# Attention: scores directly behind the probabilities product, output tiles in another order, part of the placing on ScalarE's queue

**Profiler page.** How to read it: one execution, slowest core, us unless ns; L and a number is a source line. 1 busy time by engine, 2 the same in 40 slices (tenths; PEclk the granted TensorE clock), 3 DMA queues, 4 the chain that set the end, 5 groups by cost and what they waited for, 6 DMA issues and landing times.

```text
span 1133.2 us, 24909 instructions
## 1 busy us (share of the span) xinstructions
PE 1085.6 (96%) x8096; PEld 902.0 (80%) x8096; DVE 689.6 (61%) x1119; ACT 456.1 (40%) x902; POOL 271.3 (24%) x414
## 2 busy tenths in 40 slices
PE   5999986899999999999999999999999998999998
PEld 5888876687788888788888888887888776777877
DVE  2455544666667666676765767656676675455554
ACT  4888763333333333233333333333333334233442
POOL 2212102422222222223322222322222323122220
PEclk9999988899999999999999999999999999999999
DMA  7777722223232232321323122232322326256654
GB/s 205 222 212 236 229 69 64 78 63 92 54 95 83 54 99 65 95 79 53 95 63 100 53 85 83 65 99 54 95 83 54 100 50 193 114 153 176 189 171 144
DMA packets 91340, 123.70 MB, mean 109 GB/s; under 512 B 26907, under 2 KB 44962, under 8 KB 91174
## 3 DMA queue, kind: packets, MB, share of 16 engines
q1 hardware_dynamic: 81766, 105.66, 32.5%
q10 hardware_dynamic: 9536, 17.57, 5.0%
HBM read 64.44 MB, written 25.17 MB: 79 GB/s over the span
## 4 chain that ended last, share of the span: by engine, by line
PE 74%; SPq 4%; DVE 2%; DMA 2%; issue 2%; POOL 1%; ACT 1%; DVEq 0%; POOLq 0%; ACTq 0%
PE o_ps L1198 11%; PE o_ps L1200 10%; PE o_ps L1199 10%; PE s_ps L1166 5%; PE bank L1146 5%; PE bank L1148 5%; PE bank L1147 5%; PE bank L1149 5%; PE bank L1150 5%; PE bank L1183 3%; PE s_ps L684 3%; SPq L1030 2%; PE s_ps L685 2%; PE s_ps L686 2%; PE bank L659 1%
## 5 line engine op out<-in xcount | busy, mean ns | idle before, releaser
L1401 POOL TENSOR_TENSOR rot<-rot_a,rot_b 128x512 f32<-128x512 f32 x128 | 193.1, 1519 | 581.8 <-DVE rot_b L1458 581.8
L1198 PE MATMUL o_ps<-n_hi,c_hi 128*128 128x512 f32 x512 | 210.2, 411 | 4.0 <-DVE c_lo L1498 4.0
L1200 PE MATMUL o_ps<-n_hi,c_lo 128*128 128x512 f32 x512 | 203.4, 397 | 0.0
L1199 PE MATMUL o_ps<-n_lo,c_hi 128*128 128x512 f32 x512 | 203.1, 397 | 0.0
L1498 DVE TENSOR_TENSOR c_lo<-bank,c_hi 128x1024 fp32r<-128x1024 f32 x64 | 78.3, 1224 | 151.3 <-ACT c_hi L1345 151.3
L1146 PE MATMUL bank<-q_split,w_hi 128*128 128x256 f32 x512 | 146.4, 286 | 3.0 <-PEq L69 3.0
L1148 PE MATMUL bank<-q_split,w_hi 128*128 128x256 f32 x512 | 146.1, 285 | 0.0
L1147 PE MATMUL bank<-q_split,w_lo 128*128 128x256 f32 x512 | 146.1, 285 | 0.0
L1149 PE MATMUL bank<-q_split,w 128*128 128x256 f32 x512 | 145.9, 285 | 0.0
L1150 PE MATMUL bank<-q_split,w 128*128 128x256 f32 x512 | 145.8, 285 | 0.0
L1198 PEld LDWEIGHTS o_ps<-n_hi,c_hi 128*128 128x128 f32 x512 | 96.9, 189 | 49.1 <-issue 30.6
(11 more groups left out here) (168 smaller groups left out, 1889.6 us busy)
## 6 DMA issues: line engine op xcount, KB each, us to landing
heads<-rot SPq DMA_DIRECT2D x512, 64.0 KB, 2.0
x_in<-in_x SPq DMA_DIRECT2D x16, 512.0 KB, 6.1
wo<-in_L_attn_w_o SPq DMA_DIRECT2D x8, 1024.0 KB, 5.5
x_res<-in_x SPq DMA_DIRECT2D x16, 512.0 KB, 4.2
s_x<-x_out SPq DMA_DIRECT2D x16, 512.0 KB, 3.2
out<-heads ACTq DMA_DIRECT2D x32, 256.0 KB, 3.4
rot<-s_x ACTq DMA_DIRECT2D x28, 256.0 KB, 3.2
n_lo<-s_lora_bf SPq DMA_DIRECT2D x100, 64.0 KB, 2.8
```

The costliest lines, as they stand in the source:

```text
L1198: pe.matmul(o_ps[:, tl, :], c_hi[:, j, toks], w["n_hi"][:, n, :], start=(n == 0), stop=False)
L1199: pe.matmul(o_ps[:, tl, :], c_hi[:, j, toks], w["n_lo"][:, n, :], start=False, stop=False)
L1200: mm = pe.matmul(o_ps[:, tl, :], c_lo[:, j, toks], w["n_hi"][:, n, :], start=False, stop=(n == 15))
L1401: nc.gpsimd.tensor_tensor(rot[:, :, g, :], rot_a[g % 2][:, :, :], rot_b[g % 2][:, :, :], ALU.add).then_inc(rope_added, 1)
```

**Starting point.**

| | before |
|---|---|
| time, median of 3 (lowest to highest) | 1134.96 us (1134.03 to 1136.49) |
| time of the profiled execution | 1135.3 us |
| its span | 1133.2 us |
| TensorE matmul busy | 1085.6 us, 96% |
| VectorE busy | 689.6 us, 61% |
| ScalarE busy | 456.1 us, 40% |
| GpSimd busy | 271.3 us, 24% |
| granted TensorE clock, mean | 0.988 of full |
| chain that ended last: TensorE | 74% |
| chain that ended last: queue of the sync engine | 4% |

**Computes.**

```python
h = einsum('bct,bcd->bdt', x, cond_weights[itok_B_0_15])
q = (rmsnorm(h @ w_qa, g_qa) @ w_qb)                # 32 heads, 128 nope + 64 rope features
kv = h @ w_kva; k_c, k_rope = kv[..., :64], kv[..., 64:]
k_nope, v = split(rmsnorm(k_c, g_kva) @ w_kvb)
q_rope, k_rope = rope(q_rope), rope(k_rope)          # a * cos + rotate_half(a) * sin
attn = softmax(([q_nope, q_rope] @ [k_nope, k_rope].T) * 192 ** -0.5)
x = x + (attn @ v) @ w_o
x = x + ffn(adapter_layer(x))                        # weights picked by slot; 4-bit weights dequantised
```

**Modification.**

- On TensorE, `scores` comes directly behind `weigh`; before, 12 output matmuls stood between each `weigh` and the following `scores`, and 12 behind the scores. Now a whole tile of output products (24) stands ahead of `weigh`, and a whole tile behind the scores.
- In `output`, all products of `c_hi` come first and those of `c_lo` last, with the wait for `c_lo` between them.
- Of the 16 transfers of a half that place rotated queries, five of the second eight are issued by ScalarE instead of the sync engine.
- The addition of the fourth group (`g == 3`) is done by VectorE, directly behind the products that it adds, instead of GpSimd.
- In the last chunk, the dequantising steps and the unpacking stand at other places of VectorE's order, and `spread_groups` at other places of TensorE's.

```diff
--- before.py
+++ after.py
@@ -1026,6 +1026,8 @@
                         sp.wait_ge(scored, u)
                     for h in range(4):
                         for x in range(2):
+                            if g == 2 and 2 * h + x > 2:
+                                continue
                             row = (64 if h % 2 == 0 else 0) + HR * x
                             sp.dma_start(heads[row:row + HR, h, g:g + 2, :], rot[HR * h:HR * h + HR, x, g:g + 2, :])\
                                 .then_inc(rope_placed, 16)
@@ -1191,12 +1193,13 @@
                     if hf == 0 and not first:
                         pe.wait_ge(x_added, 2 * c - 1 + tl)
                     pe.wait_ge(c_hi_done, 2 * u + tl + 1)
-                    pe.wait_ge(c_lo_done, 2 * u + tl + 1)
                 toks = slice(tl * P, (tl + 1) * P)
-                for j in pairs:
-                    n = 8 * hf + 2 * (j % 4) + j // 4
+                rows = {j: 8 * hf + 2 * (j % 4) + j // 4 for j in pairs}
+                for j, n in rows.items():
                     pe.matmul(o_ps[:, tl, :], c_hi[:, j, toks], w["n_hi"][:, n, :], start=(n == 0), stop=False)
                     pe.matmul(o_ps[:, tl, :], c_hi[:, j, toks], w["n_lo"][:, n, :], start=False, stop=False)
+                pe.wait_ge(c_lo_done, 2 * u + tl + 1)
+                for j, n in rows.items():
                     mm = pe.matmul(o_ps[:, tl, :], c_lo[:, j, toks], w["n_hi"][:, n, :], start=False, stop=(n == 15))
                 if pairs[-1] == HH // 2 - 1:
                     mm.then_inc(out_done, 1)
@@ -1208,9 +1211,8 @@
             scores(0, 0, True)
             queries(0, 1, True)
             weigh(0, 0, False)
-            output(0, 0, 0, early, True)
             scores(0, 1, False)
-            output(0, 0, 0, late, True)
+            output(0, 0, 0, every, True)
 
             def spread_groups(j):
 
@@ -1267,33 +1269,30 @@
                     mm = pe.matmul(dst, w_lo[:, j, k::4], wf[:, j, :], start=False, stop=(j == 3))
                 mm.then_inc(c_mul, 1)
 
+            def tile_behind_queries(c, hf, first, spreads):
+
+                if spreads:
+                    spread_groups(spreads[0])
+                output(c, hf, 1, early, first)
+                if spreads:
+                    spread_groups(spreads[1])
+                output(c, hf, 1, late, first)
+
             def chunk(c, first, last=False):
                 queries(c, 0, False)
-                if last:
-                    spread_groups(0)
-                output(c - 1, 0, 1, early, first)
+                tile_behind_queries(c - 1, 0, first, (0, 1) if last else None)
                 weigh(c - 1, 1, False)
-                output(c - 1, 0, 1, late, first)
-                if last:
-                    spread_groups(1)
-                output(c - 1, 1, 0, early, first)
                 if last:
                     pe.wait_ge(half_done, 2)
                 scores(c, 0, False)
-                output(c - 1, 1, 0, late, first)
+                output(c - 1, 1, 0, every, first)
                 queries(c, 1, False)
-                if last:
-                    spread_groups(2)
-                output(c - 1, 1, 1, early, first)
+                tile_behind_queries(c - 1, 1, first, (2, 3) if last else None)
                 weigh(c, 0, False)
-                output(c - 1, 1, 1, late, first)
-                if last:
-                    spread_groups(3)
-                output(c, 0, 0, early, False)
                 if last:
                     pe.wait_ge(half_done, 4)
                 scores(c, 1, False)
-                output(c, 0, 0, late, False)
+                output(c, 0, 0, every, False)
 
             chunk(1, True)
             with pe.Fori(2, NC - 1) as c:
@@ -1331,6 +1330,17 @@
                     nc.scalar.activation(heads[64:128, 1:4:2, g, :], source[64:128, :, :], ACT.Copy)\
                         .then_inc(nope_copied, 1)
 
+            def place_last(c, hf):
+
+                act.wait_ge(rope_added, 8 * c + 4 * hf + 4)
+                for h in (1, 2, 3):
+                    for x in range(2):
+                        if 2 * h + x < 3:
+                            continue
+                        row = (64 if h % 2 == 0 else 0) + HR * x
+                        act.dma_start(heads[row:row + HR, h, 2:4, :], rot[HR * h:HR * h + HR, x, 2:4, :])\
+                            .then_inc(rope_placed, 16)
+
             def weighed_hi(c, hf, first=False):
 
                 u = 2 * c + hf
@@ -1351,16 +1361,20 @@
             def chunk(c, last):
                 exps(c - 1, 1)
                 nope(c, 0, False)
+                place_last(c, 0)
                 weighed_hi(c - 1, 1)
                 exps(c, 0)
                 nope(c, 1, False)
+                place_last(c, 1)
                 if not last:
                     split_q(c + 1)
                 weighed_hi(c, 0)
 
             nope(0, 0, True)
+            place_last(0, 0)
             exps(0, 0)
             nope(0, 1, False)
+            place_last(0, 1)
             split_q(1)
             weighed_hi(0, 0, True)
             with act.Fori(1, NC - 1) as c:
@@ -1394,7 +1408,7 @@
         def _(pool):
             def add(c, hf, first):
                 u = 2 * c + hf
-                for g in range(4):
+                for g in range(3):
                     pool.wait_ge(rope_scaled, 4 * u + g + 1)
                     if g == 0 and not first:
                         pool.wait_ge(rope_placed, 256 * u)
@@ -1452,13 +1466,17 @@
                 for g in groups:
                     dve.wait_ge(q_bank, 8 * u + 2 * g + 1)
                     if not (first and g < 2):
-                        dve.wait_ge(rope_added, 4 * u + g - 1)
+                        dve.wait_ge(rope_added, 4 * u + max(g - 1, 0))
                     for m, dst in enumerate((rot_a[g % 2], rot_b[g % 2])):
                         src = bank[:, (2 * g) % 4, m, :].rearrange("p (b s) -> p b s", s=S)
                         ins = nc.vector.tensor_tensor(dst[:, :, :].rearrange("p x (b s) -> p x b s", s=S),
                                                       src.unsqueeze(1).to_broadcast(both),
                                                       tab[:, m, :, :].unsqueeze(2).to_broadcast(both), ALU.mult)
                     ins.then_inc(rope_scaled, 1)
+                    if g == 3:
+                        dve.wait_ge(rope_scaled, 4 * u + 4)
+                        nc.vector.tensor_tensor(rot[:, :, g, :], rot_a[g % 2][:, :, :], rot_b[g % 2][:, :, :],
+                                                ALU.add).then_inc(rope_added, 1)
 
             sv = soft[:, :].rearrange("p (h k) -> p h k", k=S)
 
@@ -1552,10 +1570,12 @@
                 rope(c, 0, (2, 3), False)
                 if last:
                     dequantise(0)
+                    dequantise(1)
                 weighed_lo(c - 1, 1)
+                shift(c, 0)
                 if last:
-                    dequantise(1)
-                shift(c, 0)
+                    unpack_rows(2)
+                    unpack_rows(3)
                 rope(c, 1, (0,), False)
                 sums(c, 0)
                 rope(c, 1, (1,), False)
@@ -1565,13 +1585,10 @@
                 if not last:
                     split_q(c + 1)
                 if last:
-                    unpack_rows(2)
                     dequantise(2)
+                    dequantise(3)
                 weighed_lo(c, 0)
                 residual(c - 1, 1, first)
-                if last:
-                    unpack_rows(3)
-                    dequantise(3)
                 shift(c, 1)
 
             rope(0, 0, range(4), True)
```

**Effect.** The kernel now needs 1.0% less time.

| | before | after |
|---|---|---|
| time, median (lowest to highest) | 1135.29 us (1134.03 to 1136.49) | 1123.63 us (1122.31 to 1125.12) |
| ratio to before, 95% interval | | 0.9898 (0.9881 to 0.9915) |
| span of the profiled execution | 1133.2 us | 1122.0 us |

What follows compares the result with a forecast made beforehand. The prediction took TensorE, busy 96% of the span, to bound the kernel, with only its losses between its own products to win. Sum: 1134.96 - 6.2 + 0.8 = 1129.5 us, range 1123 to 1138.

Steps and rivals of the forecast that it cites:

- One change of product size saved in each half: Between probabilities product and scores on TensorE: one way back and one way in saved, 0.2 us each, 6.2 us over 31.
- The scores about 2.9 us earlier, with 0.3 us to spare: Scores would start at about 571.3 against 574.27; ScalarE's last transfer of placed heads lands near 570.5, leaving 0.3 us.
- Low parts wanted late don't hold TensorE: In the output products, the low parts, now wanted 3.7 us after the high ones, shouldn't hold TensorE.
- 0.8 us of waits added in all: Allowance for waits on TensorE, those in the last chunk included: 0.8 us in all, added to the time.

**Why the prediction held, and what it missed.**

- **The time.** I had forecast 1129.5 us, from 1123 to 1138. It came to 1123.6, a gain of 11.7 us where 5.5 was forecast: the right way, but twice the size, and only 0.6 us inside the range. About 4 us of the gain are idle time at the two ends of the attention stage, for which the sum had nothing, so that the time still fell into the range is in part luck.
- **One change of product size saved in each half: right.** The small products (the probabilities product, called `weigh`, and `scores`) were cut into the full-size output products at two places; put directly behind each other, one way back and one way in are saved. I took 0.2 us for each of 31 halves of a chunk, 6.2 us. In the 25 halves of the middle of the attention stage TensorE took 602.0 us before and 598.0 after, 3.9 us or 0.16 a half, and that is net of 0.8 us of waits that came in. The half without the residual saves 0.23 us, 24.08 to 23.85; the one in which VectorE also adds the residual only 0.1, since its placed queries land late. With six output products put between the two small products again, and nothing else changed, the 25 halves took 602.2. So the gain of the middle is the saved change between small and large products. "TensorEngine Tiling (Array Packing)" of the Trainium skill, Key Properties, states that changing the tiling mode drains the engine; the trace agrees, with 0.43 us instead of 0.23 for the first full product behind each group of small ones. Between the two small products, which differ in shape as well, no such step shows: the scores start 1.05 us behind the start of a probabilities product of 1.05 us.
- **The scores about 2.9 us earlier, with 0.3 us to spare: right.** They start 2.9 to 3.0 us earlier behind the queries: with the last landing in the half with the residual, and just behind the probabilities product in the other. That this rests on the placing was shown from both sides. With all transfers on the sync engine and the fourth addition on GpSimd, but everything else as in the kernel after, it took 1268.5 us; with only the addition back on GpSimd, 1133.3 us, which gives up 9.6 of the 11.7 us.
- **Low parts wanted late don't hold TensorE: right, and more than that.** No output product of the low part waits. With these products inside the tile as before, the kernel takes 1141.8 us, 18.2 more.
- **The step that missed: 0.8 us of waits added in all, and nothing at the ends of the attention stage.** I held that only what TensorE loses between its own products could be won. The middle did add 0.8 us of waits. But the kernel before also waited at the two ends, and there the change gains 6.1 us, which the sum had only as six halves at 0.2. The first five halves went from 127.3 to 124.3 us. Their first scores waited 8.45 us for placed queries and now wait 6.16, but the half behind them loses most of that again (1.7 us longer); the scores of the fourth and fifth half waited 1.22 and 1.69 us and now 0.59 and 0.80. The last two halves went from 60.2 to 58.5, with waits for dequantised weights of 0.89 us instead of 1.92. From the last probabilities product to the adapter weights it takes 16.5 us instead of 17.8, as the first output product no longer waits for the low part; the low parts put last alone, in the kernel before, also brought this to 16.5, and put back inside the tile they brought it to 17.8.
- **The main cause, then:** TensorE waits less at the two ends of the attention stage, and changes product size once less in each half. Of 11.2 us between the profiled spans, 6.1 lie at the two ends: 4.2 us are idle time that is gone, 1.0 to 1.4 the saved change of size in six halves (an estimate, at the 0.16 to 0.23 us of the middle), and the rest, under 1 us, was not parted. 3.9 us are the middle, the saved change of size less the new waits. 1.1 lie in stretches that the change doesn't touch. The parts work only together: the five transfers and the addition moved in the old order took 1164.4 us, the new order with the placing as before 1268.5, the low parts last in the old order 1137.6, all slower than before.
- **What the placing did at the start.** The first scores waited 8.45 to 8.46 us in each kernel with the old placing, whatever the order, and 6.2 to 6.3 in each with the new one (6.81 with the addition back on GpSimd). So that wait is the placing's.
- **What stays open.** How the rest of the first five halves is shared between the placing and TensorE's order was not parted. The new places of the dequantising steps were not run by themselves; every kernel with the old ones and the old order of TensorE has a wait of 1.73 or 1.74 us for dequantised weights, and none of those with the new ones waits more than 0.89 us for them. With six output products between the small ones the kernel took 1125.2 us: it loses the gain of the middle and, in its profile, gets most of it back at the ends. So the value of the scores directly behind the probabilities product, all told, is 1.5 us by the medians, and can't be told from none by these runs; the step that was right in the middle may be worth nothing in the total.

**What to carry to other kernels.**

Count a kernel's first and last rounds apart from its steady ones: a value from the middle times the number of rounds missed half of this gain. When a consumer is moved ahead, price every producer's last landing against its new start; here 0.7 us on one addition decided 9.6 us. Here ScalarE computed nothing while it issued transfers, so put them where the issuing engine's next input is still far off: five issues behind a full output tile did not delay the high part (1.23 us behind the probabilities product's start, as before), and without that tile they delayed it to 1.98 and 3.15 us and the kernel by 30 us.

**What the runs showed of the hardware.**

- A wait can cost twice. With the new order and the old placing, an idle time of 2.93 us ahead of the scores was followed by a granted clock of 0.50, which is 1.2 GHz, and by scores of 3.64 us instead of 1.93; at four other places of that trace, behind 2.86 to 3.15 us of idle time, the scores took 1.93. With the low parts last in the kernel before, scores behind 1.96 us of idle time took 2.89 us (mean clock 0.67 over 287 to 290), where in the kernel before the same scores, behind 1.69 us, took 1.93 (clock 1.00).
- ScalarE issues a transfer about every 0.64 us, as the sync engine does (3.27 us for five, 6.90 for eleven), and holds its own next instruction until it is through: with the transfers moved in the old order, the probabilities product started at 581.81 and the high part only at 583.79, behind the last issue. The Trainium skill's "Perfetto Trace Analysis", DMA Optimizations, says that spreading transfers over engines that can issue them may help where issuing is what bounds; the trace agrees at the first scores, 180.44 us against 183.66 with five of 16 transfers and the fourth addition moved, but the engine that takes them over pays with its own time.
